# Where the edge counts of a graph kernel become an attention mask, who casts the edge indices, and who adds the MLP bias

## What was changed

- The mask of a count tile is made in two places. In the first layer norm ScalarE writes only `Ln(2 * count + 2^-60)`, which SyncE stores in DRAM. Ahead of and within the first head VectorE finishes each tile after it has been read back into `Lr` (`count_table`: a multiply and minimum, then a subtract and multiply), and SyncE stores the finished tile for the other heads and layers. In that head SyncE issues the reads of `Lr` in place of ScalarE.
- ScalarE casts the two edge index arrays; VectorE did. VectorE's memset of `eT` goes. The one-hot rows and windows past the last group are left out; the first window and one-hot rows are made ahead of reading the flag, and the first weighted window is made in two pieces.
- The bias after the second MLP product was one bf16 matmul per tile on TensorE (40 in all). It is read as a row into `bo_rows` and added to `x` by GpSimd (`add_b2`).
- Some work between the edge groups moves to later groups, and TensorE makes the first condition rows ahead of `tables_done`.

```diff
 QK_STORES = {0: (0,), 1: (1,), 4: (2,)}
-ACT_L_AT = {2: (3,), 3: (4,), 4: (5, 6), 5: (7,), 6: (8,), 7: (9,)}
-DVE_L_AT = {2: (3,), 3: (4,), 4: (5,), 5: (6,), 6: (7,), 7: (8,), 8: (9,)}
+ACT_L_AT = {1: (4,), 2: (5,), 3: (6,), 4: (7, 8), 5: (9,)}
+FALL = 2.0e27
+LN2 = math.log(2.0)
 EARLY_STATS = 5
...
                 sp.dma_start(bo_rows[:], T["L0_gnn_bo"][bass.ds(l, 1), :].broadcast_to([P, D])).then_inc(bo_in, 16)
+
+            def load_b2(l):
+                sp.wait_ge(S["bo_added"], START + l * PER["bo_added"] + NT)
+                sp.dma_start(bo_rows[:], T["L0_gnn_m_b2"][bass.ds(l, 1), :].broadcast_to([P, D])).then_inc(b2_in, 16)
...
             for n, t in enumerate(L_ORDER):
-                sp.wait_ge(mask_done, n + 1)
+                sp.wait_ge(log_made, n + 1)
                 sp.dma_start(l_dram[t], CW[:, 0, t, :]).then_inc(l_stored[L_STORE[n]], 16)
...
                 load_stacks(l, slice(S2, CKINDS, 2), slice(S2, CKINDS, 2), stacks2_in)
-                sp.dma_start(stacks[SLOTS * C16:SLOTS * C16 + 3, MB2_AT:MB2_AT + 1, :],
-                             b_stack[:, MB2:KINDS, bass.ds(l, 1), :].rearrange("i k o d -> i k (o d)")).then_inc(stacks2_in, 16)
                 for n in range(AHEAD_PIECES, AHEAD_PIECES + 2):
                     load_piece(l, n)
+                if l == 0:
+                    for i in range(NT + 1):
+                        if i < NT:
+                            sp.wait_ge(l_made, i + 1)
+                            sp.dma_start(l_dram[i], Lr[:, i % LBUFS, 0:N]).then_inc(l_out[i % LBUFS], 16)
+                        if i:
+                            sp.wait_ge(l_out[(i - 1) % LBUFS], 16 * ((i - 1) // LBUFS + 1))
+                            sp.wait_ge(S["masked"], START + i)
+                            sp.dma_start(Lr[:, (i - 1) % LBUFS, 0:N], l_dram[(i + 3) % NT]).then_inc(l_in[(i - 1) % LBUFS], 16)
+                        if i == 4:
+                            load_piece(l, AHEAD_PIECES + 2)
                 if ahead:
                     sp.wait_ge(S["v_ready"], START + l * PER["v_ready"] + NT)
-                    sp.wait_ge(S["bo_added"], START + l * PER["bo_added"] + NT)
                     start_rows(l + 1)
-                    load_bo(l + 1)
-                for n in range(AHEAD_PIECES + 2, PER["piece_split"]):
+                load_b2(l)
+                for n in range(AHEAD_PIECES + 2 + (l == 0), PER["piece_split"]):
                     load_piece(l, n)
                 if ahead:
                     for n in range(AHEAD_PIECES):
                         load_piece(l + 1, n)
+                    sp.wait_ge(S["b2_added"], START + l * PER["b2_added"] + NT)
+                    load_bo(l + 1)
...
-            between = {6: (cond_rest,), 9: (last_x,)}
+            between = {8: (cond_rest,), 10: (last_x,)}
             pool.wait_ge(eplan, 2)
+            def weigh(c, lo, hi):
+                for part in range(3):
+                    oh = win[:, c % 2, lo * GK:hi * GK, 0, :].rearrange("p (g b) w -> p g b w", b=GK)
+                    o = win[:, c % 2, lo * GK:hi * GK, 1 + part, :].rearrange("p (g b) w -> p g b w", b=GK)
+                    wp = wpart[:, part, c * CHUNK_G + lo:c * CHUNK_G + hi, :]
+                    m = pool.tensor_tensor(o, oh, wp.unsqueeze(3).to_broadcast([P, hi - lo, GK, WIN]), ALU.mult)
+                m.then_inc(e_parts, 1)
+
+            pool.wait_ge(e_win, 1)
+            weigh(0, 0, 1)
+            weigh(0, 1, CHUNK_G)
             flag = pool.value_load(grow_i[0:1, NG:NG + 1], min_val=0, max_val=1)
             for c in range(NCH):
-                with pool.If(flag < 1):
-                    pool.wait_ge(e_win, c + 1)
-                    for part in range(3):
-                        oh = win[:, c % 2, :, 0, :].rearrange("p (g b) w -> p g b w", b=GK)
-                        o = win[:, c % 2, :, 1 + part, :].rearrange("p (g b) w -> p g b w", b=GK)
-                        wp = wpart[:, part, c * CHUNK_G:(c + 1) * CHUNK_G, :]
-                        m = pool.tensor_tensor(o, oh, wp.unsqueeze(3).to_broadcast([P, CHUNK_G, GK, WIN]), ALU.mult)
-                    m.then_inc(e_parts, 1)
-                    pool.wait_ge(e_parts, c + 1)
+                if c:
+                    with pool.If(flag < 1):
+                        pool.wait_ge(e_win, c + 1)
+                        weigh(c, 0, CHUNK_G)
+                        pool.wait_ge(e_parts, c + 2)
                 for work in between.get(c, ()):
...
                     pool.tensor_tensor(x[:, t, :], x[:, t, :], bo_rows[:], ALU.add).then_inc(S["bo_added"], 1)
+
+                def add_b2(t):
+                    wait("centered", NT + t + 1)
+                    pool.tensor_tensor(x[:, t, :], x[:, t, :], bo_rows[:], ALU.add).then_inc(S["b2_added"], 1)
...
                     rest(MLP2 + n)
+                pool.wait_ge(b2_in, l * 16 + 16)
                 for c in range(GROUPS):
+                    add_b2(2 * c)
+                    add_b2(2 * c + 1)
                     h_rest(c, 0)
...
                     act.activation(iota_h[:], iota_i[:], ACT.Copy).then_inc(iota_cast, 1)
+                    act.wait_ge(src_in, 32)
+                    act.activation(ef[:, 0, :], src_i[:], ACT.Copy).then_inc(src_cast, 1)
+                    act.wait_ge(dst_in, 48)
+                    act.activation(ef[:, 2, :], dst_i[:], ACT.Copy).then_inc(dst_cast, 1)
             act.wait_ge(iota_cast, 1)
...
-            between = {4: (biases,), 6: (lambda: row_hi(0),), 12: (sines,), 14: (lambda: silu(0), lambda: silu(1)), 17: (lambda: silu(2), lambda: silu(3)),
-                       20: (cond_copy,), 22: (lambda: row_hi(1),), 28: (lambda: row_hi(2),), 31: (cond_stack,),
+            between = {6: (biases,), 8: (lambda: row_hi(0),), 13: (sines,), 17: (lambda: silu(0), lambda: silu(1)), 21: (lambda: row_hi(1),),
+                       23: (lambda: silu(2), lambda: silu(3)), 28: (cond_copy,), 31: (lambda: row_hi(2),), 39: (cond_stack,),
                        **{44 + 2 * n: (lambda n=n: first_hi(n),) for n in range(AHEAD_PIECES)}}
...
                 t = L_ORDER[n]
-                act.activation(CW[:, 0, t, :], CW[:, 0, t, :], ACT.Ln, bias=tiny[:]).then_inc(mask_ln, 1)
-                act.wait_ge(mask_ln, 2 * n + 1)
-                if n >= 2:
-                    act.wait_ge(mask_done, n - 1)
-                act.activation(lneg[:, n % 2, :], CW[:, 0, t, :], ACT.Relu, bias=drop[:], scale=ABSENT / 40).then_inc(mask_ln, 1)
+                act.activation(CW[:, 0, t, :], CW[:, 0, t, :], ACT.Ln, bias=tiny[:], scale=2.0).then_inc(log_made, 1)
...
                                    accum_out=rsum[:, i % 4:i % 4 + 1]).then_inc(S["exped"], 1)
+                    if l == 0 and i < NT:
+                        return
                     wait("masked", i + 1)
...
                         y_hi_(t)
-                    elif l == 0:
-                        log_counts(2)
                     for name in JOBS_AT.get(t, ()):
...
             for n in range(2):
-                log_counts(n)
+                for i in ((0, 1, 2), (3,))[n]:
+                    log_counts(i)
                 act.wait_ge(S["y_turned"], START + n + 1)
...
             m.then_inc(f_set, 1)
-            dve.memset(eT[:], -1.0).then_inc(dchain, 1)
-            link_n = [1]
+            link_n = [0]
...
-            dve.wait_ge(src_in, 32)
-            dve.tensor_copy(ef[:, 0, :], src_i[:]).then_inc(src_cast, 1)
-            dve.wait_ge(dst_in, 48)
-            dve.tensor_copy(ef[:, 2, :], dst_i[:]).then_inc(dst_cast, 1)
             dve.wait_ge(dst_cast, 1)
...
+            window(0, slice(0, CHUNK_G))
+            for j in range(AHEAD):
+                for b in range(GK if j == DVE_GROUP else GK - 1):
+                    sources(j, b, slice(j, j + 1))
             flag = dve.value_load(grow_i[0:1, NG:NG + 1], min_val=0, max_val=1)
-            with dve.If(flag < 1):
-                window(0, slice(0, CHUNK_G))
-                for j in range(AHEAD):
-                    for b in range(GK if j == DVE_GROUP else GK - 1):
-                        sources(j, b, slice(j, j + 1))
...
                     dve.tensor_tensor(weights, weights, sums[:, 2], ALU.add).then_inc(e_chain, 1)
-                    sources(j + AHEAD, 0, ahead)
+                    if i * UNROLL_G + j + AHEAD < NG:
+                        sources(j + AHEAD, 0, ahead)
                     dve.wait_ge(e_chain, at + 2)
                     dve.tensor_tensor(weights, weights, sums[:, 3], ALU.add).then_inc(e_chain, 1)
-                    sources(j + AHEAD, 1, ahead)
-                    if (j + AHEAD) % UNROLL_G == DVE_GROUP:
-                        sources(j + AHEAD, 2, ahead)
+                    if i * UNROLL_G + j + AHEAD < NG:
+                        sources(j + AHEAD, 1, ahead)
+                        if (j + AHEAD) % UNROLL_G == DVE_GROUP:
+                            sources(j + AHEAD, 2, ahead)
                     if j == 0:
```

(78 more changed lines are left out.)

## What the kernel has to compute

```python
def _sparse_attention(x, src, dst, wq, bq, wk, bk, wv, bv, wo, bo):
    ...
    scores = jnp.einsum('ehd,ehd->eh', q[src], k[dst])
    smax = jax.ops.segment_max(scores, src, num_segments=N)
    ex = jnp.exp(scores - smax[src])
    denom = jax.ops.segment_sum(ex, src, num_segments=N)
    attn = ex / denom[src]
    out = jax.ops.segment_sum(attn[:, :, None] * v[dst], src, num_segments=N)
    return out.reshape(N, D) @ wo + bo
...
for i in range(NUM_BLOCKS):
    y = _cond_layer_norm(x, cond, s1_w[i], s1_b[i], b1_w[i], b1_b[i])
    x = x + _sparse_attention(y, src, dst, wq[i], bq[i], wk[i], bk[i], wv[i], bv[i], wo[i], bo[i])
    y = _cond_layer_norm(x, cond, s2_w[i], s2_b[i], b2_w[i], b2_b[i])
    x = x + jax.nn.relu(y @ m_w1[i] + m_b1[i]) @ m_w2[i] + m_b2[i]
...
x = _layernorm(x + gnn(x, src, dst, node_vec1))
x = _layernorm(x + segment_sum(x[dst] * edge_weight[:, None], src) @ weight.T)
```

## The kernel as it stood

| | value |
|---|---|
| median of three runs | 1897.14 us |
| profiled execution, its own time | 1893.53 us |
| its span | 1891.7 us |
| TensorE (PE) busy | 1765.5 us, 93% |
| VectorE (DVE) busy | 1273.4 us, 67% |
| ScalarE (ACT) busy | 915.1 us, 48% |
| GpSimd (POOL) busy | 362.1 us, 19% |
| chain that ended last | PE 77%, DVE 13%, issue 5% |
| from 60 to 210 us: DVE / PE busy | 142.92 / 99.46 us of 150 |
| from 540 to 620 us (MLP and start of layer 1): PE / POOL busy | 80.00 / 29.40 us of 80 |
| edge tables complete, layer 0 begins | 189.8 us |

### Its profile

The page is one execution under the profiler, slowest core; times in us unless marked ns, Lnnn a source line. Parts: engine busy times, 40 slices in busy tenths (PEclk is TensorE's granted clock), DMA queues, the critical chain, the costliest instruction groups (busy, mean ns, idle before and its releaser), DMA issues.

```text
span 1891.7 us, 30938 instructions
## 1 busy us (share of the span) xinstructions
PE 1765.5 (93%) x11881; PEld 1510.1 (80%) x11881; DVE 1273.4 (67%) x2425; ACT 915.1 (48%) x1472; POOL 362.1 (19%) x482
## 2 busy tenths in 40 slices
PE   4755799999999999999999999999999999999898
PEld 3655588888887888888888888888878888888777
DVE  8999955766866566667655766767556667575744
ACT  8796744544542345445523544545325445453221
POOL 3222330000252200000532000004420000034201
PEclk9899999999999999999999999999999999999999
DMA  3040652422310223223200422323003223241121
GB/s 126 2 128 2 259 190 75 140 93 86 128 57 16 70 94 126 88 93 115 84 27 27 137 93 88 126 88 100 23 16 126 88 93 128 86 143 50 41 80 70
DMA packets 63926, 170.31 MB, mean 90 GB/s; under 512 B 5977, under 2 KB 24186, under 8 KB 63773
## 3 DMA queue, kind: packets, MB, share of 16 engines
q10 hardware_dynamic: 23040, 102.41, 16.2%
q1 hardware_dynamic: 40740, 65.91, 10.7%
HBM read 146.58 MB, written 17.02 MB: 86 GB/s over the span
## 4 chain that ended last, share of the span: by engine, by line
PE 77%; DVE 13%; issue 5%; ACT 2%; DMA 1%; DVEq 1%; POOL 1%; SPq 0%; POOLq 0%; ACTq 0%
PE ps L1464 66%; PE ps L1681 9%; DVE onehot L1028 2%; PE ps L1601 1%; DVE prob L1220 1%; DVE PT_lo L1236 1%; DVE CW L1062 1%; DVE CW L1064 1%; DVE CW L1060 1%; DVE CW L1067 1%; ACT PT_hi L835 1%; DMA piece<-in_L_gnn_m_w_dram 1%; DVEq L1052 1%; PE ps L1896 1%; DMA stacks_sb<-b_stack 0%
## 5 line engine op out<-in xcount | busy, mean ns | idle before, releaser
L835 ACT ACTIVATE PT_hi<-ps 128x512 fp32r<-128x512 f32 x400 | 238.5, 596 | 245.3 <-PE ps L1681 244.5
L1236 DVE TENSOR_TENSOR PT_lo<-ps,PT_hi 128x512 fp32r<-128x512 f32 x400 | 274.2, 686 | 49.8 <-ACT PT_hi L835 42.3
L819 ACT ACTIVATE prob<-prob,nmax 128x1250 f32<-128x1250 f32 x160 | 214.0, 1338 | 138.9 <-DVE nmax L1220 138.9
L1681 PE MATMUL ps<-ident,prob 128*128 128x128 f32 x1600 | 248.4, 278 | 12.3 <-DVE PT_lo L1236 12.2
L1220 DVE CUSTOM_DVE_ANT_0 prob<-ps,Lr 128x1250 f32<-128x1250 f32 x160 | 232.2, 1451 | 33.6 <-PE ps L1464 31.9
L1681 PEld LDWEIGHTS ps<-ident,prob 128*128 128x128 f32 x1600 | 181.7, 140 | 79.2 <-DVE PT_lo L1236 61.4
L1464 PE MATMUL ps<-PT_hi,v_hi 128*128 128x256 f32 x800 | 228.0, 285 | 1.2 <-DVE PT_lo L1236 1.2
L1464 PE MATMUL ps<-PT_lo,v_hi 128*128 128x256 f32 x800 | 226.1, 283 | 0.0
L1464 PE MATMUL ps<-PT_hi,v_lo 128*128 128x256 f32 x800 | 225.9, 282 | 0.0
L1464 PE MATMUL ps<-yT,wqk_hi 128*128 128x512 f32 (+1 forms) x768 | 213.0, 364 | 4.3 <-DVE yT L1173 4.3
L1464 PE MATMUL ps<-k_hi,q_hi 128*128 128x512 f32 (+2 forms) x480 | 192.3, 401 | 1.1 <-DMA stacks_sb<-b_stack 0.5
(11 more groups left out here) (200 smaller groups left out, 3695.8 us busy)
## 6 DMA issues: line engine op xcount, KB each, us to landing
Lr<-l_table ACTq DMA_DIRECT2D x160, 625.0 KB, 3.8
piece<-in_L_gnn_m_w_dram SPq DMA_DIRECT2D x32, 256.0 KB, 2.6
w_table<-CW SPq DMA_DIRECT2D x5, 1250.0 KB, 8.5
l_table<-CW SPq DMA_DIRECT2D x10, 625.0 KB, 3.1
prob<-w_table SPq DMA_DIRECT2D x10, 625.0 KB, 3.9
x<-in_x_dram SPq DMA_DIRECT2D x2, 2304.0 KB
CW<-CW SPq DMA_DIRECT2D x7, 625.0 KB
piece<-in_L_gnn_wo_dram SPq DMA_DIRECT2D x16, 256.0 KB, 2.6
```

Source lines behind the costliest of these rows:

```text
L819: act.activation(buf, buf, ACT.Exp, bias=nmax[:, i % 4:i % 4 + 1], scale=-1.0, accum_out=rsum[:, i % 4:i % 4 + 1]).then_inc(S["exped"], 1)
L835: act.activation(o, i, ACT.Copy).then_inc(S["pt_hi"], 1)
L1236: dve.tensor_tensor(lo, i, hi.bitcast(F32), ALU.subtract).then_inc(S["pt_split"], 1)
L1681: m = pe.transpose(bank(5 + n % 2, at * P, (at + 1) * P), prob[:, (NT * h + 2 * g + j) % 3, d * P:(d + 1) * P], ident[:])
```

## Timing with the edit

The kernel needs nearly the same time, 0.4% less.

The changed kernel takes 1889.18 us (median of six runs, 1888.17 to 1890.37) against 1897.01 us before: 7.8 us less, a ratio of 0.996 with a 95% interval of 0.9948 to 0.9973. It is faster, by about half of the forecast 16.5 us, and the time lies just above the upper bound of 1889 us.

What follows compares the result with a forecast made beforehand. VectorE was taken to bound the edge stage, and TensorE the kernel from layer 0 on. Terms 8.5 + 5 - 6 + 9 = 16.5 us gave 1880.5 us, between 1873 and 1889 us.

Steps and rivals of the forecast that it cites:

- VectorE's free time: First head: VectorE has 25.4 us free in 70 us, but two tiles in one group of about 11 us overfill it.
- the 6 us for the first head: First head: finishing mask tiles on VectorE, estimated at 2.4 us a tile and at most 2.9, loses 6 us.
- The edge stage: Start and end of the edge stage with the early condition rows: 8 to 9 us gained, 8.5 in the sum.
- TensorE's first product: Start of the edge stage: casts on ScalarE, a third of a window and the later flag bring it forward about 4 us.
- Seven one-hot rows and a window less at the end: End of the edge loop: they fall away on VectorE, where they count in full, about 3.5 us gained.
- The condition rows: End of the edge stage: making these rows early on TensorE saves about 1 us.
- The layer norm of layer 0: First layer norm: VectorE drops ten combinations of 1.45 us; 5 us gained, with what lies just before.
- The MLP: MLPs: 40 bias matmuls leave a gapless TensorE, about 0.23 us each, 9 us gained in all.
- The way to the other side: First head: one SyncE queue stalls TensorE 2.5 us more per tile and GpSimd's adds delay; near 1902 us; slower 0.02.
- GpSimd's adds: MLPs: forty adds fit GpSimd's idle time; in the slower case they hold up the low part of the hidden tiles.

## Afterwards

### Why the prediction was too hopeful: the first head cost twice what was counted

The prediction summed four stages: 8.5 us gained in the edge stage, 5 in the first layer norm, 6 lost in the first head, 9 gained in the MLPs, so 16.5 us and 1880.5 us. The kernel went from 1897.01 to 1889.18 us, 7.8 us. Read from one execution of each kernel, the four are 5.8 and 4.7 gained, 12.4 lost and 8.5 gained, 6.6 us in sum.

**The main cause.** The first head (from its first score row to that of the second head) became 12.4 us longer, 73.8 us before and 86.2 after, and with it the gain of the start and of the layer norm, 10.5 us, was gone. What is left is the MLP: with the move of the MLP bias alone the kernel took 1887.7 us, 8.0 us less than the kernel before took beside it. The loss in the head is that of the two passes with which VectorE finishes each tile of the mask there, 2.26 us a tile, and of nothing else: with the passes cut to one column (the masks left unfinished), every transfer and wait left in place, the head took 73.0 us and the kernel 1873.65 us.

**The step that failed: VectorE's free time, and with it the 6 us for the first head.** The head goes through its score rows in groups of two, 11.0 us each before. The prediction counted 25.4 free us of VectorE in 70 us of the head and let the passes run into it until a group was overfull. Its 6 us are not split, but by its own figures a group with two finished tiles comes to 12.8 us (some 8 busy and two tiles of 2.4), 1.8 us more than before. Such a group took 14.7 us, 3.7 more. There are two of them; the stretch from the first score row to the fourth, with tiles 2 to 4, grew by 3.6 us and the last group, with one tile, by 1.5, which makes the 12.4.

The windows over one group of the first head, from the mask of row 5 to that of row 7 (us; then TensorE, weight loads, VectorE, ScalarE and GpSimd busy): the kernel before, the kernel after, the kernel after with one of the two tiles finished ahead of the mask of the next score row, and the same with this tile behind that mask.

```profile
279.27:290.28 11.01, 11.01 (x76) 9.61 (x75) 8.32 (x17) 6.41 (x12) 1.29 (x1) 1.00 0.43 136
275.96:290.66 14.70, 11.51 (x76) 9.59 (x76) 12.59 (x21) 6.30 (x11) 1.29 (x1) 1.00 0.51 174
273.99:286.74 12.75, 11.26 (x76) 9.53 (x76) 10.64 (x22) 6.31 (x11) 1.29 (x1) 1.00 0.60 200
272.40:283.82 11.42, 11.24 (x77) 9.54 (x75) 10.45 (x22) 6.39 (x12) 1.29 (x1) 1.00 0.67 225
```

With one tile a group had about 10.6 us of VectorE work, less than TensorE's 11.0, and still took 12.75 us with the tile that stands ahead of the mask, and 12.98 with only the one between two of the five rounds of transposed score rows. The free time was there, but in other places of the queue. VectorE works its queue in the order of the program, so a pass delays all that stands behind it. Here is the chain that ended last in the kernel after, in order of time (start us, us, what), through one group of the first head. L1166 and L1168 are the two passes, L1265 makes the low part of a transposed round, L1249 masks a score row, ACT L848 is its exponential, and L1269 makes the low part of the attention output:

```profile
270.42 1.38 DVE Lr L1166
271.82 0.81 DVE Lr L1168
272.64 1.20 DVE PT_lo L1265 x2
273.83 1.38 DVE Lr L1166
...
275.96 1.45 DVE prob L1249
...
277.57 1.13 issue
278.70 0.19 ACT prob L848
...
279.27 0.35 DVE oT_lo L1269
279.62 0.14 issue
279.76 0.94 PE ps L1498 x3
```

Read it downwards: the passes of one tile, the low parts of two transposed rounds that waited behind them, the passes of the next tile, the mask of the score row that waited behind those. That mask holds ScalarE, whose rows for the same moment (timeline: start us, us, then what it is) are

```profile
277.46 1.34 ACT L848 ACTIVATE prob<-prob,nmax 128x1250 f32<-128x1250 f32 x1 [5.03 <-DVE nmax L1249]
278.70 0.18 ACT L848 ACTIVATION_READ_ACCUMULATOR prob<-prob,nmax 128x1 f32 x1
278.79 0.36 ACT L871 ACTIVATE oT_hi<-ps 128x256 fp32r<-128x256 f32 x1
```

ScalarE was idle for 5.03 us before its exponential, and behind the exponential in its queue stands the high part of the attention output, for which VectorE's low part and then TensorE's projection wait. The tile between the transposed rounds reaches TensorE by another wait, that of the products with the values for the low part of a transposed round (5.1 us in three groups when only this tile was finished, against 4.4 us for the attention output when only the other was). So 2.26 us of passes, on an engine that was busy for 8.3 of 11.0 us, cost a group 1.7 us by the one wait and 2.0 by the other. Behind the mask the same passes run while ScalarE makes the exponential:

```profile
273.78 1.46 DVE L1166 SCALAR_TENSOR_TENSOR Lr<-Lr 128x1250 f32<-128x1250 f32 x1
...
273.89 1.34 ACT L848 ACTIVATE prob<-prob,nmax 128x1250 f32<-128x1250 f32 x1 [0.85 <-DVE nmax L1249]
...
275.27 0.81 DVE L1168 TENSOR_SCALAR Lr<-Lr 128x1250 f32<-128x1250 f32 x1
```

These rows are from the kernel in which only one tile of a group is finished and stands behind the mask: its group takes 11.42 us, 1.3 us less than with the same tile ahead of the mask. With both tiles in full and that one tile moved, the group went from 14.70 to 13.39 us and the kernel to 1884.65 us. The 2.4 us that such a group is still longer than before are the sum of what the two tiles cost one at a time, 2.0 us between the transposed rounds and 0.4 behind the mask. VectorE is busy for 12.4 us of these 13.4, so that 1.4 of the 2.4 us would be there in any order.

The Trainium skill, "Perfetto Trace Analysis", section "Identifying the Most-Contended Engine", finds the bottleneck by the highest occupancy, and judges TensorE by MFU or by the busy share of its weight loads, not by that of its matmuls. In 79 us of this head in the kernel after, the weight loads were busy for 55.39 us and VectorE for 60.36, so that reading points at VectorE, though it was idle for a quarter of the time, and the runs agree that the passes there cost 13 us. By the same page's "Optimization Strategy" one looks for the gaps of the engine to be kept busy and for what ends them; TensorE's gaps here were ended by VectorE's low parts, and that reading agrees with the runs.

**The edge stage: right in kind, smaller in size.** Expected were 8.5 us, measured 5.8 up to the first centred rows. The casts on ScalarE (0.51 and 0.52 us where VectorE took 2.54 and 1.39), the part of a window and the later flag brought TensorE's first product forward by 4.1 us, as expected. But VectorE's first add came only 3.3 us earlier, held for 1.85 us by a DMA that zeroes a tile (18.86 to 18.92 us in all six traces of this edge stage). Seven one-hot rows and a window less at the end gave 1.3 us, not 3.5: once they are gone, VectorE is idle between the groups of edges (0.65 and 0.38 us, by the profile behind its own add). Both times the next limit stood closer behind the first than the term allowed. The condition rows, which TensorE now starts ahead of the complete tables, gave 1.2 us where about 1 was expected. No run tests these three one by one; they are read from the traces, and the moment of the complete tables varied by 2.4 us (184.29 to 186.68) between runs with the same edge stage.

**The layer norm of layer 0: near what was expected.** 4.7 us against 5, in one pair of executions. In this pair the clock granted to TensorE was at the lower of its two levels while the kernel after made its first values, and no more while the kernel before did (below). Against the kernel with the MLP bias alone, whose layer norm is that of the kernel before and whose first score row came at 254.36 us, it would be 7.2 us.

**The MLP: as expected.** Forty matmuls of the bias were taken from TensorE at an estimated 0.23 us each, 9 us expected; the four MLPs gained 8.5 us in the whole change and 8.7 with the bias alone. GpSimd's forty adds took its busy time in an MLP from 42.2 to 54.5 us of some 84 and held nothing up that can be seen. The Trainium skill, "TensorE: Matmul & The Clock Gate", section "Wait — 56ns, not 53.3ns?", gives 215.7 ns from start to start for 512 columns at full clock; forty of them would be an estimated 8.6 us, and the traces agree.

**The way to the other side** that was named, transfers of the finished tiles through one SyncE queue, did not show: with the passes cut to one column and all these transfers kept, the groups were at 11.02 us, as before the change. Its figure was also added up wrongly: ten tiles at 2.5 us on top of 1880.5 us make 1905.5 us, not 1902. GpSimd's adds, the other half of it, did not lengthen the MLPs.

### What to carry to other kernels

Free time of an in-order engine is not a sum but a set of places: before work is moved to a half-idle engine, look at what stands behind it in that queue and who waits for it, and charge nearly the whole pass where someone does (here 1.7 to 2.0 of 2.26 us). The place to look for is one where the engine would wait anyway, here behind the mask, while ScalarE makes the exponential: there 2.26 us cost 0.4 as long as the sum of the work still fitted. And a change of several parts can hide that one part carries it all; the trace's milestones by stage, and one run with that part alone, tell it.

### What the hardware showed that was not expected

The passes were slower where GpSimd worked beside them. Undisturbed the second pass takes 0.81 us and the first 1.45; while GpSimd's ten adds of the attention bias ran, two of them took

```profile
230.20 13.41 POOL L650 TENSOR_TENSOR x<-x,bo_rows 128x512 f32<-128x512 f32 x10 [4.19 <-DMA bo_rows<-in_L_gnn_bo_dram]
...
230.72 1.77 DVE L1168 TENSOR_SCALAR Lr<-Lr 128x1250 f32<-128x1250 f32 x1
...
242.72 2.21 DVE L1166 SCALAR_TENSOR_TENSOR Lr<-Lr 128x1250 f32<-128x1250 f32 x1
```

1.77 and 2.21 us, 1.7 us more together, and both stand ahead of the first transposes. The Trainium skill, "SBUF — State Buffer", section "SBUF: two separate sides", tells of a port pair that a GpSimd instruction, or a VectorE instruction in a 2-port mode or with two SBUF inputs, holds for its whole length while the other waits. The two rows fit it: each pass is longer by at most one of GpSimd's adds (1.29 us). No run here took GpSimd's adds away to prove it, and what the 1.7 us cost the kernel is not shown.

The clock granted to TensorE is at its lower level around the start of layer 0, in both kernels. In the kernel after, in the windows below, it is 1.00 from 185 to 188 us, in which TensorE was busy for 1.62 of 3 us, about 0.5 (1.2 GHz) from 188 to 195.1 us, in which the first values product falls, and 1.00 again. So that product, with the two condition rows behind it, took 5.3 us from 191.36 us on, where before it took 3.6: there the clock was at 0.50 from 190 to 196 us and back at its upper level when the product started, at 197.55 us. In this pair of executions the earlier start of the layer was thus worth 1.7 us less than its distance. Such a stretch can also come twice: with the MLP bias alone moved, the clock was at the lower level around 192 to 198 us, 1.00 from 200 to 212 and 0.57 from 212 to 216 us, and the first score row came 2.5 us later than in the kernel before, though the code up to there is the same (the first centred rows started at 191.13 us, against 191.12).

```profile
185.00:188.00 3.00, 1.62 (x8) 0.74 (x8) 2.68 (x5) 2.69 (x3) 2.65 (x3) 1.00 0.63 248
188.00:191.30 3.30, 1.88 (x7) 1.02 (x6) 1.63 (x4) 2.42 (x3) 3.30 (x3) 0.53 1.01 405
191.30:195.10 3.80, 3.74 (x9) 2.93 (x10) 2.57 (x5) 0.99 (x2) 1.50 (x2) 0.51 1.02 405
195.10:199.00 3.90, 3.90 (x21) 3.00 (x20) 1.35 (x2) 2.40 (x3) 0.00 (x0) 1.00 1.02 406
```
